# Two-layer convolution and state-space kernel: Layer 1 without GpSimd, its last pairs reordered, and the final MLP in column halves

## The edit

Layer 1: GpSimd's products of `xc` and `zs` are gone. VectorE had multiplied s by zs, then dt by that, and then added D times GpSimd's product; it now multiplies s by dt, adds D times `xc`, and multiplies by `zs`. It finishes each pair before it begins the next. On TensorE the last pair is centred (in banks 0 and 1) before `output_of((0, 1))`, and `variance_of((2, 3))` comes before `output_of((2, 3))`. On ScalarE the Ln and Exp of the first two directions stand on both sides of the last squares. Two `keep_warm` calls are new, of 5 and 6 matmuls.

MLP: the hidden tile uses all eight banks, four for each half of the columns. Gelu, the second projection, the last addition and the store each go in two column halves.

```diff
             pe.wait_ge(dt_ready, 3)
             for i in range(2):
                 centre(1, i, 2)
+            pe.wait_ge(dt_ready, PAIRS)
+            keep_warm(WARM[4], 6)
             pe.wait_ge(yg_ready, 3)
-            pe.wait_ge(dt_ready, PAIRS)
             for i in range(2):
                 centre(2, i, 3)
...
             pe.wait_ge(sqL_ready, 3)
-            pe.wait_ge(sz_ready, PAIRS)
+            pe.wait_ge(u_ready, PAIRS)
             variance_of((0, 1))
-            output_of((0, 1))
             for i in range(2):
                 pe.wait_ge(yg_ready, PAIRS + i)
-                centre(3, i, 3)
-            output_of((2, 3))
+                centre(3, i, 0)
+            output_of((0, 1))
             pe.wait_ge(sqL_ready, 5)
             variance_of((2, 3))
+            output_of((2, 3))
+            pe.wait_ge(lnL_ready, 1)
+            keep_warm(WARM[5], 2)
...
-            keep_warm(WARM[5], 7)
+            keep_warm(WARM[6], 7)
             pe.wait_ge(w1g_ready, 1)
-            for r in range(R):
-                rows = slice(C * r, C * (r + 1))
-                for c in range(2):
-                    if r == 0:
-                        pe.wait_ge(tn2_ready, c + 1)
-                    last = mm(quarter(bank(HID_BANKS[r]), c), w1g[rows], quarter(tn2, c)[rows], start=True, stop=True)
+            for c in range(2):
+                pe.wait_ge(tn2_ready, c + 1)
+                for r in range(R):
+                    last = mm(quarter(bank(HID_BANKS[c][r]), c), w1g[Q4[r]], quarter(tn2, c)[Q4[r]], start=True, stop=True)
                 last.then_inc(h_in, 1)
-            for r in range(R):
-                pe.wait_ge(h_ready, r + 1)
-                last = mm(bank(W2_BANK, HALF, slice(C * r, C * (r + 1))), part("w2"), hidden[:, r], start=True, stop=True)
-            last.then_inc(w2_in, 1)
+            for c in range(2):
+                pe.wait_ge(h_ready, c + 1)
+                for r in range(R):
+                    last = mm(quarter(bank(W2_BANKS[c]), c)[Q4[r]], part("w2"), quarter(hidden[:, r], c), start=True, stop=True)
+                last.then_inc(w2_in, 1)
...
-            deviations_of(0)
-            square_last(0, 3)
-            square_last(1, 3)
-            deviations_of(1)
+            logs_of(0)
+            square_last(0, 0)
+            square_last(1, 0)
+            inverses_of(0)
+            logs_of(1)
+            inverses_of(1)
...
-            for r in range(R):
-                act.wait_ge(h_in, r + 1)
-                fn(hidden[:, r], bank(HID_BANKS[r]), ACT.Gelu, bias=b_1[:]).then_inc(h_ready, 1)
+            for c in range(2):
+                act.wait_ge(h_in, c + 1)
+                cols = slice(HALF // 2 * c, HALF // 2 * (c + 1))
+                fn(hidden[:, :, cols], ps[:, HID_BANKS[c][0]:HID_BANKS[c][-1] + 1, cols], ACT.Gelu, bias=b_1[:]).then_inc(h_ready, 1)
...
-            def gated_states(q, sl):
+            def stepped(q, sl):
                 dve.wait_ge(s_in, q // 2 + 1)
+                dve.wait_ge(dt_ready, q + 1)
+                v.tensor_tensor(tiles(dt, q), slot(sl, q), tiles(dt, q), ALU.mult).then_inc(u_ready, 1)
...
             state_products(0)
-            gated_states(0, 0)
-            gated_states(1, 2)
-            for q in range(2):
-                stepped(q, BOTH)
-                with_direct(q, BOTH, u_ready, q + 1)
+            for q, sl in ((0, 0), (1, 2)):
+                stepped(q, sl)
+                with_direct(q)
+                gated(q, q + 1)
             state_products(1)
-            gated_states(2, 0)
-            gated_states(3, 1)
-            stepped(2, BOTH)
-            with_direct(2, BOTH, u_ready, 3)
-            for n, which in ((4, FIRST), (5, SECOND)):
-                stepped(3, which)
-                with_direct(3, which, u_ready, n)
+            stepped(2, 0)
+            with_direct(2)
+            gated(2, 3)
+            stepped(3, 1)
+            for i in range(2):
+                with_direct(3, slice(i, i + 1))
+                gated(3, PAIRS + i, slice(i, i + 1))
...
-            def convolved_gated(q):
-                pool.wait_ge(xc_ready, q + 1)
-                pool.wait_ge(zs_ready, ZS_AT[q])
-                g.tensor_tensor(tiles(yb, q), tiles(xc, q), tiles(zs, q), ALU.mult).then_inc(xz_ready, 1)
-
-            for q in range(PAIRS):
-                convolved_gated(q)
```

More of the change, by code:

```diff
@@ L227, in bank_pair @@
             return ps[:, b[0]:b[0] + 2, 0:HALF]
-        CEN2_BANK, VAR2_BANKS, HID_BANKS, W2_BANK = 4, (5, 6), (0, 1, 2, 3), 6
+        CEN2_BANK, VAR2_BANKS, HID_BANKS, W2_BANKS = 4, (5, 6), ((0, 1, 2, 3), (4, 5, 6, 7)), (0, 1)
         Q4 = [slice(C * r, C * (r + 1)) for r in range(R)]
         ZEROED = 8
-        WARM = (6, 1, 4, 10, 4, 4)
+        WARM = (6, 1, 4, 10, 5, 6, 4)
         loaded = {n: sem(n + "_loaded") for n in PACKS}
@@ L263, in build @@
             "conv_ready", "xc_ready", "z_ready", "zs_ready", "b_in", "c_in", "bs_ready", "bc_ready", "dt_in"])
-        (dt_ready, s_in, xz_ready, sz_ready, u_ready, yg_ready, cenL_in, sqL_ready,
+        (dt_ready, s_in, w_ready, u_ready, yg_ready, cenL_in, sqL_ready,
          varL_in) = map(sem, [
-            "dt_ready", "s_in", "xz_ready", "sz_ready", "u_ready", "yg_ready",
+            "dt_ready", "s_in", "w_ready", "u_ready", "yg_ready",
             "cenL_in", "sqL_ready", "varL_in"])
@@ L291, in _ @@
                 sp.dma_start(dst[0:P // 2, n * i:last], src[0:P // 2, n * i + 1:last + 1]).then_inc(x2_loaded[i], 16)
-            sp.wait_ge(fin_ready, 1)
-            sp.dma_start(out, fin[:]).then_inc(stored, 16)
-            sp.wait_ge(stored, 16)
+            for c in range(2):
+                sp.wait_ge(fin_ready, c + 1)
+                sp.dma_start(quarter(out, c), quarter(fin, c)).then_inc(stored, 16)
+            sp.wait_ge(stored, 2 * 16)
         @block.tensor
@@ L430, in _ @@
             mm(bank(X1_BANK), part("f2"), half(xprod, 0), start=True, stop=True).then_inc(x1_in, 1)
-            keep_warm(WARM[4], 7)
+            keep_warm(WARM[6], 7)
             def turn_tokens(d, n):
@@ L593, in _ @@
                 mm(quarter(bank(VAR2_BANKS[c]), c), part("mean32"), quarter(sq2, c), start=True, stop=True).then_inc(var2_in, 1)
-            keep_warm(WARM[5], 7)
+            keep_warm(WARM[6], 7)
             pe.wait_ge(w1g_ready, 1)
-            for r in range(R):
-                rows = slice(C * r, C * (r + 1))
-                for c in range(2):
-                    if r == 0:
-                        pe.wait_ge(tn2_ready, c + 1)
-                    last = mm(quarter(bank(HID_BANKS[r]), c), w1g[rows], quarter(tn2, c)[rows], start=True, stop=True)
-                last.then_inc(h_in, 1)
-            for r in range(R):
-                pe.wait_ge(h_ready, r + 1)
-                last = mm(bank(W2_BANK, HALF, slice(C * r, C * (r + 1))), part("w2"), hidden[:, r], start=True, stop=True)
-            last.then_inc(w2_in, 1)
+            for c in range(2):
+                pe.wait_ge(tn2_ready, c + 1)
+                for r in range(R):
+                    last = mm(quarter(bank(HID_BANKS[c][r]), c), w1g[Q4[r]], quarter(tn2, c)[Q4[r]], start=True, stop=True)
+                last.then_inc(h_in, 1)
+            for c in range(2):
[3 more added lines that the diff above has]
+                last.then_inc(w2_in, 1)
         @block.scalar
@@ L719, in square_last, with logs_of, inverses_of @@
                 fn(sqs[:, q, i, 0:COLS[q // 2]], bank(2 * sl + i, COLS[q // 2]), ACT.Square).then_inc(sqL_ready, 1)
-            def deviations_of(n):
+            def logs_of(n):
                 act.wait_ge(varL_in, n + 1)
                 fn(rsd[:, 2 * n:2 * n + 2], bank_pair(VARL_BANKS[n]), ACT.Ln, bias=part("eps_b")).then_inc(lnL_ready, 1)
+            def inverses_of(n):
                 act.wait_ge(lnL_ready, n + 1)
@@ L918, in _ @@
             ZS_AT = (1, 3, 2, 4)
-            def gated_states(q, sl):
+            def stepped(q, sl):
                 dve.wait_ge(s_in, q // 2 + 1)
-                dve.wait_ge(zs_ready, ZS_AT[q])
[L923 to L937, removed]
-            state_products(0)
-            gated_states(0, 0)
-            gated_states(1, 2)
-            for q in range(2):
-                stepped(q, BOTH)
-                with_direct(q, BOTH, u_ready, q + 1)
@@ L945, in _, with with_direct @@
-            state_products(1)
-            gated_states(2, 0)
-            gated_states(3, 1)
-            stepped(2, BOTH)
-            with_direct(2, BOTH, u_ready, 3)
-            for n, which in ((4, FIRST), (5, SECOND)):
-                stepped(3, which)
-                with_direct(3, which, u_ready, n)
+                dve.wait_ge(dt_ready, q + 1)
+                v.tensor_tensor(tiles(dt, q), slot(sl, q), tiles(dt, q), ALU.mult).then_inc(u_ready, 1)
+            def with_direct(q, which=slice(0, 2)):
+                dve.wait_ge(u_ready, q + 1)
+                dve.wait_ge(xc_ready, q + 1)
```

(27 more changed lines are left out.)

## What the kernel has to compute

```python
xp = xf @ in_w
xi, z = jnp.split(xp, 2, axis=-1)
# xc: depthwise 3x3 convolution of xi, then silu
xs = xc @ xproj_w
Bs, Cs = jnp.split(xs, 2, axis=-1)
dt = jax.nn.softplus(Bs @ dt_w + dt_b)
y = dt * jnp.sum(Bs * Cs, axis=-1, keepdims=True) + xc * D
y = y * jax.nn.silu(z)
y = _ln(y, nrm_g, nrm_b)
y = y @ out_w
...
x = agg + shortcut                 # agg: mean of the four copies, flipped back
h = _ln(x, ln2_g, ln2_b)
h = jax.nn.gelu(h @ w1 + b1, approximate=False) @ w2 + b2
return shortcut + h
```

## The kernel as it stood

| what | value |
|---|---|
| time before, median of 2 runs | 93.36 us (92.69 to 94.03) |
| time of the profiled execution | 92.68 us |
| span of its slowest core (core 6), mean granted TensorE clock | 90.9 us, 0.944 |
| span and clock of cores 0, 1, 4 | 89.3, 90.8, 89.9 us, all 0.962 |
| span and clock of cores 2, 3, 5, 7 | 89.2 (0.999), 87.5 (1.000), 86.7 (1.000), 88.9 us (0.978) |
| busy on core 6 | PE 75.3, PEld 46.6, ACT 49.4, DVE 36.0, POOL 13.3 us |
| chain that ended last, core 6 | PE 55%, DVE 19%, ACT 17%, issue 6% |
| granted clock on core 6, 71.0 to 75.7 us | 0.50 |
| granted clock on core 5, 71.0 to 75.7 us | 1.00 |
| the four matmul instructions that centre a pair of 128 x 312, core 6 | 1.32 us at 69.03 us, 2.45 us at 73.23 us |

### Profiler output for the unedited kernel

How to read it: one execution, slowest core, us unless ns; L and a number is a source line. 1 busy time by engine, 2 the same in 40 slices (tenths; PEclk the granted TensorE clock), 3 DMA queues, 4 the chain that set the end, 5 groups by cost and what they waited for, 6 DMA issues and landing times.

```text
span 90.9 us, 1380 instructions; the slowest of 8 cores (86.7 to 90.9 us)
## 1 busy us (share of the span) xinstructions
PE 75.3 (83%) x544; PEld 46.6 (51%) x544; DVE 36.0 (40%) x90; ACT 49.4 (54%) x86; POOL 13.3 (15%) x20
## 2 busy tenths in 40 slices
PE   5999989869886899879999999969655699478770
PEld 5968876429332664558657736634222252138510
DVE  1011280565924053497000040899599243060220
ACT  5027952489329755993535449638265362605940
POOL 6004607400000000000005140338000000000000
PEclk9999999999999999999999999999999555975999
DMA  2989991000000000000830000000000000000001
GB/s 32 228 208 306 291 311 73 0 0 0 7 0 0 0 0 4 0 0 4 215 89 7 0 0 0 0 0 0 0 0 0 7 0 0 0 0 0 0 0 65
DMA packets 1430, 4.20 MB, mean 46 GB/s; under 512 B 192, under 2 KB 448, under 8 KB 1424
## 3 DMA queue, kind: packets, MB, share of 16 engines
q1 hardware_dynamic: 1424, 4.12, 16.5%
HBM read 3.28 MB, written 0.15 MB: 38 GB/s over the span
## 4 chain that ended last, share of the span: by engine, by line
PE 55%; DVE 19%; ACT 17%; issue 6%; DVEq 0%; ACTq 0%
PE ps L467 11%; PE ps L303 5%; PE ps L566 5%; PE ps L342 4%; PE ps L504 4%; DVE dt L932 4%; PE ps L492 3%; DVE yb L936 3%; PE ps L478 3%; PE ps L443 2%; ACT rs L622 2%; PE ps L605 2%; ACT rs L624 2%; PE ps L307 2%; PE ps L395 2%
## 5 line engine op out<-in xcount | busy, mean ns | idle before, releaser
L467 PE MATMUL ps<-x_tok,pack_d_sb 128*128 128x288 f32 (+1 forms) x48 | 13.2, 424 | 0.0
L1007 POOL TENSOR_TENSOR yb<-xc,zs 128x576 f32<-128x576 f32 (+1 forms) x4 | 6.2, 1561 | 40.1 <-ACT xc L702 40.1
L467 PEld LDWEIGHTS ps<-x_tok,pack_d_sb 128*128 128x128 f32 x48 | 8.8, 189 | 4.2 <-issue 1.7
L303 PE MATMUL ps<-idle 128*128 128x128 f32 x58 | 9.7, 326 | 1.0 <-DVE idle L776 1.0
L303 PEld LDWEIGHTS ps<-idle 128*128 128x128 f32 x58 | 9.2, 238 | 1.3 <-DVE idle L776 1.0
L504 PE MATMUL ps<-yb,pack_d_sb 128*128 128x288 f32 (+1 forms) x16 | 6.2, 517 | 3.0 <-DVE yb L936 1.7
L342 PE MATMUL ps<-xa,pack_q_sb 128*32 128x288 f32 x48 | 6.5, 407 | 0.3 <-DVE xb L793 0.3
L342 PE MATMUL ps<-xb,pack_q_sb 128*32 128x288 f32 x48 | 6.4, 407 | 0.0
L702 ACT ACTIVATE xc<-ps,pack_c_sb 128x576 f32<-128x576 f32 (+1 forms) x4 | 3.0, 760 | 6.1 <-PE ps L467 6.1
L504 PEld LDWEIGHTS ps<-yb,pack_d_sb 128*128 128x128 f32 x16 | 3.2, 222 | 6.0 <-issue 2.1
L913 DVE COPY bs<-ps 128x288 f32<-128x288 f32 (+1 forms) x2 | 0.9, 464 | 10.4 <-PE ps L486 10.4
(11 more groups left out here) (185 smaller groups left out, 135.8 us busy)
## 6 DMA issues: line engine op xcount, KB each, us to landing
pack_r_sb<-pack_r SPq DMA_DIRECT2D x1, 966.5 KB, 9.6
pack_d_sb<-pack_d SPq DMA_DIRECT2D x1, 640.0 KB, 11.0
x_tok<-x_tok SPq DMA_DIRECT2D x3, 169.0 KB, 2.8
pack_q_sb<-pack_q SPq DMA_DIRECT2D x1, 408.0 KB, 6.8
pack_c_sb<-pack_c SPq DMA_DIRECT2D x1, 373.5 KB, 11.4
pack_x_sb<-pack_x SPq DMA_DIRECT2D x1, 354.0 KB, 3.6
pack_b_sb<-pack_b SPq DMA_DIRECT2D x1, 330.0 KB, 5.5
x_tok<-x_tok SPq DMA_DIRECT2D x1, 168.8 KB, 2.9
```

Of the source, the lines that this page charges most:

```text
L303: mm(ps[:, b, 0:P], idle[:], idle[:], start=True, stop=True)
L467: last = mm(bank(2 * sl + i, COLS[kind]), w_conv[:, kind, k], window(x2_tok if kind else x1_tok, kind, dirs[i], k), start=(k == 0), stop=( ...
L1007: g.tensor_tensor(tiles(yb, q), tiles(xc, q), tiles(zs, q), ALU.mult).then_inc(xz_ready, 1)
```

## Expected

A chain of short steps handing over between TensorE, VectorE and ScalarE, none full, was taken as the bound. The terms 1.7 + 0.7 + 0.8 + 1.3 = 4.5 us led from 93.4 to 88.9 us, range 86.6 to 91.3.

## On the chip

Faster: a run takes 5.7% less time than it did.

The changed kernel took 88.82 us (median of 11 runs, 87.52 to 90.09), the kernel before 93.63 us (median of 10, 92.69 to 95.27). The ratio is 0.943, with a 95% interval of 0.936 to 0.950, so the change is 5.7% faster. The ratio is formed only from runs in which no die stood apart from the other; the medians are over all runs. On a second chip the same pair gave 89.11 and 93.64 us, and a ratio of 0.962 (0.957 to 0.966).

A forecast was written before the change was run, and what follows sets the result against it.

The forecast's parts named there:

- GpSimd: Layer 1: without GpSimd's products two overlapping VectorE operations (1.85, 1.96 us) fall back, 2.2 us together; 1.7 us counted.
- The order at the end: End of layer 1: projection of directions 2 and 3 runs behind the last variance, beside Ln and Exp; 0.7 us.
- The MLP: MLP: two gelus take about 1.4 us, second projection and last addition wait only for half a tile; together 0.8 us.
- The clock: TensorE's half clock, core 6 from 71.0 to 75.7 us: shorter gaps and two fillers spare some cores; 1.3 us.
- The way to the other side: Whole kernel: clock falls earlier or longer, two stores replace one, end at 94 us; slower by over 2%: chance 0.03.

## Looking back

### Why the prediction was right

The prediction was 88.9 us, with 86.6 to 91.3 as its range; 88.82 us was measured. It forecast a gain of 4.5 us in four terms, and 4.8 were measured. The main cause is that a chain of short steps became shorter at three places, 3.1 us on every core at full clock: from the moment at which VectorE first copies B out of PSUM to the last addition 31.44 us became 28.35. The largest part, 1.95 us, came with GpSimd's products gone and VectorE's operations rearranged; 0.5 us came with the new order at the end and 0.65 us with the MLP in column halves. Another 0.2 us came off behind the last addition. The other 1.5 us aren't traced to a step: the half clock that cores no longer meet there is one candidate, how late the slowest core starts another.

**GpSimd, forecast 1.7 us: measured 1.9.** The largest term. With GpSimd's products gone and VectorE's operations rearranged, and nothing else, the centring of pair 2 (the third of the four pairs of tiles) came 1.93 us earlier (13.71 in place of 15.64 us) on a core at full clock. The argument was that VectorE's two long operations (1.85 and 1.96 us) were held up by GpSimd's products beside them. That was shown: when GpSimd formed products of the same size again, which nobody waited for, two VectorE operations of 0.76 us took 1.67, and 1.45 of the 1.93 us came back. Of the other 0.48 us at least 0.30 come from the order of VectorE's operations, pair by pair, which the forecast didn't count. The forecast took 0.5 of the 2.2 us off, since TensorE still has to convolve pair 3 (the last one); that held up to VectorE's second copy of B, which came 1.65 us earlier (8.80 in place of 10.45 us). In the changed kernel the chain to that copy runs over TensorE, which convolves until 60.93 us and then centres and projects without waiting for VectorE (core 4).

**The order at the end, forecast 0.7 us: measured 0.5.** Two kernels were compared on a core at full clock: the one with only GpSimd's and VectorE's part changed, and the changed kernel with the old MLP put back. Up to the MLP they differ in this order and the fillers alone, and VectorE's second product in `directions`, behind the last variance, began 21.16 and 20.68 us after the first copy of B. The forecast started from the projection of 1.21 us at half clock and left 0.7 of it; at full clock the projection takes 0.71 us. The six idle matmuls, feared to hold up the centring that follows, didn't: it began 0.05 us after the end of the product that it needs (at 75.31 us, behind a product of 0.76 us that began at 74.50).

**The MLP, forecast 0.8 us: measured 0.65, and 0.2 behind it.** With the old MLP put back into the changed kernel, the way from the first gelu to the last addition took 2.96 us in place of 2.31. Two gelus over four banks took 1.37 us, as estimated (1.4), and the two stores saved 0.2 us instead of costing anything.

**The clock, forecast 1.3 us: not measured by itself; 1.5 us are left over on the first chip, less on the second.** This is the weakest step, and that the sum came out so near owes something to luck here. That fillers (idle matmuls in TensorE's waits) spare cores the half clock is shown: put alone into the kernel before, they brought all eight cores, from the first copy of B to the last addition, to 31.41 to 31.44 us, where the profile before had five of eight at 32.9 to 35.3. In its ten runs (80 cores) none had a mean clock under 0.967; in 15 runs of the kernel before on the same chip 29 of 120 had one. But the time of that kernel was 92.63 us against 93.64, and its ratio to the kernel before, 0.9999 (0.996 to 1.004), shows no gain. The forecast said that the slowest core counts and then took core 6 as if it were slow for its clock alone. In the kernel with the idle matmuls a core at full clock throughout, whose first copy of B came about 4 us later than that of core 6, was just as slow (90.9 us). So the clock is worth 0 to 1 us there, and the 1.5 us on the first chip are only what is left when the terms seen in the traces are taken from 4.8; no run splits them. The forecast also read the fall of core 6 as lasting from 71.0 to 75.7 us, which was only the stretch that its table looked at: it lasted from about 70.5 to 77.5 us, and a second one from 80.8 to 84.3. Nor is it known why the change gave a ratio of 0.943 on one chip and 0.962 on the other.

The way to the other side (a clock that falls earlier or for longer, and two stores, 94 us) didn't come: no core of the changed kernel's two profiles fell to half clock between 60 us and its last matmuls, and the end behind the last addition became 0.2 us shorter.

On GpSimd the Trainium skill, SBUF — State Buffer, section "Who interferes with whom", says that a VectorE instruction with two SBUF inputs and a GpSimd instruction that reads SBUF exclude each other, and that the one issued second is blocked until the first is finished. By that page the trace agrees, in both directions: the slowed operations have two SBUF inputs and ended 0.60 to 0.63 us after GpSimd's, on all eight cores; a GpSimd product that began behind a VectorE operation was drawn out (1.92 us in place of 1.50); and a VectorE product with one input in PSUM (two in 1.42 us) wasn't slowed. The 0.60 to 0.63 us are a little less than the 0.75 and 0.82 us that the operations take alone.

On the clock the Trainium skill, TensorE: Matmul & The Clock Gate, section "What's actually happening", says that the gate follows how busy TensorE has been. The trace agrees in the main. In the three profiles without the new idle matmuls TensorE waited 1.36 to 1.66 us in front of the centring of pair 2; 10 of 24 cores then fell to half clock, nine of them 0.0 to 2.4 us behind the start of that centring and one 8.2 us behind it. The other 14 waited as long and kept full clock there, so the wait alone doesn't settle it. Where idle matmuls cut that wait to 0.24 us (0.55 in the kernel before), no core of 32 fell between that centring and its last matmuls.

### What to carry to other kernels

Look at every VectorE operation that takes twice as long as its like, and see whether GpSimd is at work beside it; if the algebra lets VectorE do GpSimd's share in as many operations as it had, GpSimd's work can cost more than it saves, as it did here. On several cores, split each core's time into when the changed stretch begins and how long it takes, counted from an event that all kernels have: here that resolved 0.1 us in single profiles, where the runs of one kernel scattered by over 1 us. A gain on the core that is slowest in one profile isn't a gain in the time if another core is as late for another reason.

### What the runs showed of the hardware

The block between GpSimd and VectorE goes by who begins first. A VectorE operation that had begun kept its 0.75 or 0.82 us, and GpSimd's was drawn out (1.92 us, where the product of the same 128 x 624 that began ahead of VectorE's took 1.50); a VectorE operation that began while GpSimd worked ended 0.60 to 0.63 us after it, whether its own length was 0.75 or 0.82 us.

The start of the program has a slow phase of TensorE that the clock rows don't show. All matmuls of the first product with x, in the changed kernel: duration (least, median, most) and first and last start, first core 0, then core 3.

```profile
L320 PE MATMUL ps<-pack_x_sb,w_p x4: 687/687/820, 6.5 to 8.0; 128*128 128x288 f32 x4
```

```profile
L320 PE MATMUL ps<-pack_x_sb,w_p x4: 406/406/510, 5.0 to 5.8; 128*128 128x288 f32 x4
```

The granted clock is 1.00 on both cores in that stretch, and the matmuls take 1.7 times as long on core 0, the slowest of that profile (87.4 us against 83.5 us). Its first copy of B came at 56.98 us, that of core 3 at 53.16. That lateness of 3.8 us is complete when the matmuls on xa begin (16.45 against 12.62 us), and the slow matmuls are one part of it: 1.5 us are there when the first product starts (6.46 against 5.00 us), for which core 0 had waited for a transfer. Cores 5 and 6 also took 687 ns (the median) but began at 5.0 and 5.3 us, and their first copies of B came early, at 53.59 and 53.87 us. Whether the clock is low there and not recorded wasn't tried.
